# A recurrent two-score attention with a mixture of experts: eight score and state tiles of TensorE in one phase, block products into swapped halves, and the program laid out in a new order

## The edit

- Scores and states: PE issues the scores of tile s and the products with the state of tile s - 1 alternately, in two phases of eight matmuls (32 rows x 64 columns of the array each) instead of four phases of four.
- Swapped targets: the second half of the heads of from_block and from_state writes the other 64 rows of its bank, so that four 64 x 64 tiles of the array are used in turn instead of two. The projection of q1 (two small f32 matmuls), its rotation table and the copy of y (three pieces instead of one) undo the swap.
- The experts use one bank for both halves. ACT weighs both halves (before, DVE weighed one), and writes them with the expert innermost (wF is [P, C, E]), so the sum over experts reads consecutive elements.
- DVE computes the last product of the silu in one instruction; before, POOL took two.
- Most buffers are doubled; steps run from three tiles ahead to three behind; the loop takes tiles 8 to 27. On PE, from_block follows the increments, and the transposes of q2 and k2 precede the projection.

```diff
+AHEAD = 3
+BEHIND = 3
+LOOP = (8, 28)
...
-        wF = sb("wF", [P, E, C])
+        wF = two("wF", [P, C, E])
...
-        p_qk = p_tt = bank[0]
-        p_vl = bank[1]
+        p_qk = bank[0]
         p_ds = bank01[:, :, 0:GH * ZF]
-        p_f = [bank[2], bank[3]]
-        p_y = bank[6]
-        p_out = bank[3]
+        p_vl = p_y = p_out = bank[1]
+        p_f = bank[2]
+        p_tt = bank[3]
...
+            def score(at, c, gi, half, u):
+                p = c % 2
+                rows = slice(32 * (half * 2 + gi), 32 * (half * 2 + gi) + 32)
+                cols = slice(u * SUB, (u + 1) * SUB)
+                mm = pe.matmul(p_s2[half][cols, gi * GH * SUB:(gi + 1) * GH * SUB], k2T[p][rows, cols],
+                               q2Th[p][rows, :, cols], start=True, stop=True, skip_group_check=True)
...
+            def from_state(at, c, gi, half, u):
...
+                to = slice((u ^ half) * SUB, ((u ^ half) + 1) * SUB)
+                mm = pe.matmul(p_z[half][to, gi * GH * ZF:(gi + 1) * GH * ZF], q2T[c % 4][rows, cols], S[rows, :],
+                               start=(gi == 1), stop=True, skip_group_check=True)
...
+                for u in range(NSUB):
+                    for half in range(2):
+                        if exists(at):
+                            score(at, c, gi, half, u)
+                        if exists(old):
+                            from_state(old, co, 1 - gi, half, u)
...
+            def wait_for_increments(at, c):
                 pe.wait_ge(kv_ready, at(1))
...
+                if exists(after(at, 1)):
+                    for pair in range(2):
+                        pe.wait_ge(trig_ready[pair], at(2))
+                    pe.wait_ge(vl_ready, at(2))
...
+            def from_block(at, c):
                 for slot in range(HB):
...
                     for half in range(2):
+                        h = half * HB + slot
+                        for u in range(NSUB):
+                            rows = slice(u * SUB, (u + 1) * SUB)
+                            to = slice((u ^ half) * SUB, ((u ^ half) + 1) * SUB)
+                            mm = pe.matmul(p_z[half][to, slot * ZF:(slot + 1) * ZF], s2m[c % 2][rows, h, :],
+                                           kv[c % 4][rows, h * ZF:(h + 1) * ZF],
...
+            def step(at, c):
+                run(sum_y, at, c, -2)
+                run(experts_0, at, c, 0)
+                if exists(after(at, 0)) or exists(after(at, -1)):
+                    scores_and_states(after(at, 0), (c + 0) % NCH, 0)
+                run(values, at, c, 1)
+                if exists(after(at, 0)) or exists(after(at, -1)):
+                    scores_and_states(after(at, 0), (c + 0) % NCH, 1)
+                run(wait_for_increments, at, c, 0)
+                run(wait_for_block, at, c, -1)
+                run(transpose_x, at, c, 2)
+                run(increments, at, c, 0)
+                run(from_block, at, c, -1)
+                run(experts_1, at, c, 0)
+                run(project_out, at, c, -2)
+                run(transposes, at, c, 1)
+                run(project, at, c, 2)
             steps(pe, step)
...
+            def step(at, c):
+                run(copy_xT, at, c, 2)
+                run(mask_state, at, c, 0)
+                run(gates, at, c, 1)
+                run(half_tanh, at, c, -1)
+                run_split(copy_hi, at, c, 2)
...
+                run(weigh_1, at, c, 0)
+                run(front, at, c, 1)
+                run(copy_y, at, c, -1)
+                run(values, at, c, 2)
+                run(weigh_0, at, c, 1)
             steps(act, step)
...
-                nc.vector.tensor_reduce(f[c % 2][:, :], wF[:, :, :].rearrange("p e m -> p m e"), AX.X,
-                                        ALU.add).then_inc(f_ready, 1)
+                nc.vector.tensor_reduce(f[c % 2][:, :], wF[c % 2][:, :, :], AX.X, ALU.add).then_inc(f_ready, 1)
...
+            def step(at, c):
+                run(trig_0, at, c, 0)
+                run(weights, at, c, -1)
+                run(normalise, at, c, 1)
+                run(wait_for_logits, at, c, 0)
+                run(trig_1, at, c, 0)
+                run(largest, at, c, 0)
+                run(silu, at, c, -3)
...
+                run(mask_scores_1, at, c, -1)
+                run(choose_both, at, c, 0)
+                run_split(mask_xn, at, c, 1)
...
+                run(moments, at, c, 3)
+                run(times_q1_1, at, c, -2)
+                run(keep_chosen, at, c, 0)
+                run(times_q1_0, at, c, -2)
+                run(gate_out, at, c, -3)
+                run(denominator, at, c, 0)
+                run(mask_scores_0, at, c, -1)
+                run(wait_for_stats, at, c, 3)
+                run(inverse, at, c, 0)
+                run(variance, at, c, 3)
+                run(sum_experts, at, c, -1)
             steps(dve, step)
```

More of the change, by code:

```diff
@@ L63, in two, with four @@
             return [sb(f"{name}{i}", shape, dt) for i in range(2)]
+        def four(name, shape, dt=F32):
+            return [sb(f"{name}{i}", shape, dt) for i in range(4)]
         def sem(name):
@@ L79, in attention_moe_kernel @@
         x_sb = sb("x_sb", [P, N, C])
[L80 to L83, removed]
+        stats = two("stats", [P, 6])
+        mean_var = four("mean_var", [P, 2])
+        vare = two("vare", [P, 1])
+        rstd = two("rstd", [P, 1])
         xn = two("xn", [P, C])
-        xnT = two("xnT", [P, P])
+        xnT = four("xnT", [P, P])
         high_bits = sb("high_bits", [P, 1], U32)
-        xnT_bits = sb("xnT_bits", [P, P], U32)
-        xnT_hi = two("xnT_hi", [P, P], F32R)
-        xnT_lo = two("xnT_lo", [P, P], F32R)
+        xnT_bits = two("xnT_bits", [P, P], U32)
+        xnT_hi = four("xnT_hi", [P, P], F32R)
+        xnT_lo = four("xnT_lo", [P, P], F32R)
         w_bits = sb("w_bits", [P, NW, BANK], U32)
@@ L95, in attention_moe_kernel @@
         trig = sb("trig", [P, 2, 4 * C])
-        rot = two("rot", [P, 4 * C])
-        vl = two("vl", [P, C + E])
-        kv = two("kv", [P, H * ZF])
+        rot = four("rot", [P, 4 * C])
+        vl = four("vl", [P, C + E])
+        kv = four("kv", [P, H * ZF])
         k2T = two("k2T", [P, P])
-        q2T = two("q2T", [P, P])
+        q2T = four("q2T", [P, P])
         q2Th = two("q2Th", [P, GH, P])
         s2m = two("s2m", [P, H, SUB])
-        dS = two("dS", [P, NSUB, GH * ZF])
+        dS = four("dS", [P, NSUB, GH * ZF])
         S_lo = [sb(f"S_lo{c}", [P, GH * ZF]) for c in range(NCH)]
@@ L106, in attention_moe_kernel @@
         qZ = two("qZ", [P, H * ZF])
-        yT = sb("yT", [P, P])
-        wF = sb("wF", [P, E, C])
+        yT = two("yT", [P, P])
+        wF = two("wF", [P, C, E])
         f = two("f", [P, C])
         tanh_f = two("tanh_f", [P, C])
-        f_tanh = sb("f_tanh", [P, C])
         g = two("g", [P, C])
@@ L114, in attention_moe_kernel @@
         res = two("res", [P, C])
[L116 to L127, removed]
+        top = two("top", [P, 8])
+        idx = two("idx", [P, 8], U32)
+        logit_less_top = two("logit_less_top", [P, E])
+        exp_logit = two("exp_logit", [P, E])
+        exp_sum = two("exp_sum", [P, 1])
+        chosen_first = two("chosen_first", [P, E])
+        chosen = two("chosen", [P, E])
+        exp_chosen = two("exp_chosen", [P, E])
+        exp_chosen_sum = two("exp_chosen_sum", [P, 1])
+        denom = two("denom", [P, 1])
+        inv_denom = two("inv_denom", [P, 1])
+        wgt = two("wgt", [P, E])
         bank01 = ctx.enter_context(nc.psum_tensor("bank01", [P, 2, BANK], F32))
@@ L177, in steps, with peeled, value, after @@
         def steps(eng, step):
-            for i in range(NCH):
-                step(lambda k, s=1, i=i: s * i + k, i % NCH, first=i == 0, last=False)
-            with eng.Fori(1, B - 1) as b:
+            def peeled(s):
+                step(lambda k, m=1: m * s + k, s % NCH)
+            for s in range(-AHEAD, LOOP[0]):
+                peeled(s)
+            with eng.Fori(LOOP[0] // NCH, LOOP[1] // NCH) as b:
                 held = {}
[L188 to L191, removed]
+                def value(m, k):
+                    if (m, k) not in held:
+                        held[m, k] = eng.snap(b * (m * NCH) + k)
+                    return held[m, k]
                 for i in range(NCH):
-                    step(lambda k, s=1, i=i: value(s, s * i + k), i % NCH, first=False, last=False)
-            for i in range(N - NCH, N):
-                step(lambda k, s=1, i=i: s * i + k, i % NCH, first=False, last=i == N - 1)
+                    step(lambda k, m=1, i=i: value(m, m * i + k), i)
+            for s in range(LOOP[1], N + BEHIND):
+                peeled(s)
+        def after(at, d):
+            return lambda k, m=1: at(k + m * d, m)
         def is_peeled(at, low, high):
@@ L202, in exists, with run, run_split @@
         def exists(at):
-            return not is_peeled(at, N, N + NCH)
```

(185 more changed lines are left out.)

512 lines of the change are left out of this document (157 added, 355 removed).

## What the kernel has to compute

```python
xn = _layernorm(x, axis=-1)                      # x: 8 x 512 x 128, f32
# attention: 16 heads of 8; q1,k1,q2,k2,v = xn @ W.T, all but v rotated by position
s1 = jnp.einsum('bqhd,bkhd->bhqk', q1, k1)
s2 = jnp.einsum('bqhd,bkhd->bhqk', q2, k2)
pattern = jnp.where(causal, s1 / D * (s2 / D), 0.0)
y = jnp.einsum('bhqk,bkhd->bqhd', pattern, v).reshape(B, T, C)
s = y @ Wout.T
# experts: 8, the two best per row, weighted by their softmax
f = jnp.sum(x_sel * top_w[..., None], axis=2)
out = x + s * _silu(f)
```

## The kernel as it stood

| | before |
|---|---|
| median of 3 runs | 343.85 us (343.73 to 343.97) |
| profiled execution, its own time | 343.49 us |
| span of the profiled execution | 341.6 us |
| granted TensorE clock, mean | 0.998 |
| busy in the span: PE, DVE, ACT, POOL | 325.6, 285.0, 166.2, 230.2 us |
| chain that ended last: PE, ACT, DVE, POOL | 79%, 10%, 5%, 3% |

### Profiler output for the unedited kernel

One profiled execution on the slowest core, in us unless ns is written; L12 is line 12 of the kernel. 1 busy time (PEld: TensorE's weight loads), 2 busy tenths in 40 slices (PEclk: granted clock), 3 DMA queues, 4 the chain that ended last, 5 costly groups with the idle time before them and its releaser, 6 DMA issues.

```text
span 341.6 us, 11558 instructions
## 1 busy us (share of the span) xinstructions
PE 325.6 (95%) x4232; PEld 207.2 (61%) x4232; DVE 285.0 (83%) x799; ACT 166.2 (49%) x676; POOL 230.2 (67%) x373
## 2 busy tenths in 40 slices
PE   6999999999999999999999999999999999999994
PEld 3445465666666666656666666656666565675663
DVE  1769998898888988798897988889888898979873
ACT  2344545454554544455455455445545545454540
POOL 2456787587666877668766776768776687767652
PEclk9999999999999999999999999999999999999999
DMA  7600000000000000000000000000000000000000
GB/s 203 167 2 4 10 8 11 2 11 11 10 10 8 0 8 8 8 8 8 8 0 8 8 8 8 8 0 8 8 8 8 8 8 8 0 9 12 8 10 17
DMA packets 11443, 5.52 MB, mean 16 GB/s; under 512 B 1440, under 2 KB 11424, under 8 KB 11424
## 3 DMA queue, kind: packets, MB, share of 16 engines
q1 hardware_dynamic: 10592, 5.06, 5.6%
q10 hardware_dynamic: 832, 0.20, 0.3%
HBM read 3.16 MB, written 2.10 MB: 15 GB/s over the span
## 4 chain that ended last, share of the span: by engine, by line
PE 79%; ACT 10%; DVE 5%; POOL 3%; issue 2%; POOLq 0%; DVEq 0%
PE bank L369 13%; PE bank L411 10%; PE bank L425 10%; PE bank L383 9%; PE bank L289 7%; ACT q2Th L583 7%; PE bank L290 6%; PE bank L293 6%; PE bank L345 6%; DVE f L835 4%; PE bank L284 3%; PE bank L260 3%; PE bank L334 2%; PE bank L305 2%; ACT k2T L581 2%
## 5 line engine op out<-in xcount | busy, mean ns | idle before, releaser
L383 PEld LDWEIGHTS bank<-kv,s2m 64*64 64x64 f32 x2048 | 64.7, 134 | 16.2 <-issue 12.5
L383 PE MATMUL bank<-kv,s2m 64*64 64x64 f32 x2048 | 73.5, 221 | 0.0
L645 POOL TENSOR_TENSOR kv<-rot,vl 128x1024 f32<-128x1024 f32 x32 | 62.4, 1951 | 2.5
L835 DVE TENSOR_REDUCE f<-wF 128x128 f32<-128x1024 f32 x32 | 61.7, 1927 | 1.2 <-ACT wF L546 1.2
L771 DVE TENSOR_TENSOR trig<-bank,cst 128x512 f32<-128x512 f32 x64 | 41.2, 685 | 17.6 <-ACT vl L569 13.6
L369 PE MATMUL bank<-q2Th,k2T 32*64 32x256 f32 x512 | 52.2, 398 | 3.6 <-ACT q2Th L583 0.3
L855 DVE TENSOR_TENSOR s2m<-bank,cst 128x512 f32<-128x512 f32 x64 | 41.2, 685 | 16.8 <-PE bank L369 16.8
L868 DVE TENSOR_TENSOR qZ<-bank,rot 128x512 f32<-128x512 f32 x64 | 44.3, 693 | 7.6 <-PE bank L411 7.4
L637 POOL TENSOR_TENSOR rot<-trig 128x128 f32<-128x128 f32 x64 | 29.0, 453 | 27.6 <-DVE trig L771 27.6
L560 ACT ACTIVATE dS<-bank,cst 128x128 f32<-128x128 f32 (+1 forms) x128 | 34.8, 355 | 23.2 <-PE bank L345 23.2
L700 POOL TENSOR_TENSOR rstd<-vare,cst 128x1 f32<-128x1 f32 x32 | 20.7, 648 | 37.5 <-DVE vare L750 37.5
(11 more groups left out here) (77 smaller groups left out, 554.8 us busy)
## 6 DMA issues: line engine op xcount, KB each, us to landing
x_sb<-in_L_attn_x SPq DMA_DIRECT2D x8, 256.0 KB, 5.1
out<-res SPq DMA_DIRECT2D x32, 64.0 KB, 1.5
w_e<-in_L_ffn_We SPq DMA_DIRECT2D x1, 512.0 KB, 4.7
cst<-shape_consts SPq DMA_DIRECT2D x1, 134.5 KB, 2.4
w_raw<-in_L_attn_Wq SPq DMA_DIRECT2D x2, 64.0 KB, 3.1
w_raw<-in_L_attn_Wk ACTq DMA_DIRECT2D x1, 64.0 KB, 2.6
w_raw<-in_L_attn_Wv ACTq DMA_DIRECT2D x1, 64.0 KB, 3.1
w_raw<-in_L_attn_Wout ACTq DMA_DIRECT2D x2, 32.0 KB, 3.2
```

What stands on the lines that cost most here:

```text
L383: mm = pe.matmul(p_z[half][rows, slot * ZF:(slot + 1) * ZF], s2m[p][rows, half * HB + slot, :], kv[p][rows, h * ZF:(h + 1) * ZF], start=(s ...
L645: nc.gpsimd.tensor_tensor(kv[p][:, :].rearrange("p (h d i) -> p h d i", h=H, d=D), k1.unsqueeze(2).to_broadcast([P, H, D, D]), v.unsqueeze ...
L835: nc.vector.tensor_reduce(f[c % 2][:, :], wF[:, :, :].rearrange("p e m -> p m e"), AX.X, ALU.add).then_inc(f_ready, 1)
```

## Timing with the edit

The edit saved 5.7% of the run time.

The changed kernel takes 324.37 us (median of 4 runs, 321.84 to 325.41) against 343.79 us before (median of 4 runs); the ratio is 0.9426, 95% interval 0.937 to 0.9482. The forecast was 306 us with a range of 286 to 332. Where the runs of one kernel fall into two groups more than 1.5% apart, only the faster group is compared.

What follows compares the result with a forecast made beforehand. The prediction took a loop between PE and DVE as the bound: 6.3 us on DVE and 2.3 on PE make 8.6 us a tile, 275 us for 32; with 25 and 6 us at the ends, 306 us, range 286 to 332.

Steps and rivals of the forecast that it cites:

- 8.6 was forecast: Pitch of a steady tile: 8.6 us in place of 9.96, 275 us for 32 tiles.
- PE's own work: PE per tile: after savings on the phases and the block product, its work would allow about 8.4 us.
- The loop: Between PE and DVE: block product, times_q1, mask_scores_0, sum over experts, next tile's trig passes, increments; 8.6 us a tile.
- 6.3 us of DVE: DVE's part of the loop, with passes at 0.69 us and the reduction at 1.3; estimated 6.3 us.
- 2.3 us of PE: PE's part of the loop, with the block product at its estimate; 2.3 us.
- 1.6 was forecast: PE's block product on four tiles of the array: both halves together 1.6 us, between 1.08 and 2.16.
- the forecast's own savings: PE per tile: 0.86 us from the phases of scores and states, 0.56 us from the block product.
- The two phases of eight matmuls: PE's scores and states: four phases of 0.59 us become two of 0.75 each, saving 0.86 us a tile.
- The start and the end: Time outside the 32 tiles: 25 us, plus perhaps 6 for three steps ahead and behind; 31 us.

Runs made afterwards that it cites:

- run 64: Not a follow-up run: "run" is a verb here; four 64 x 64 tiles of the array in turn execute 64 f32 matmul instructions in 1.16 us.

## Looking back

### Why the direction was right, and why the tile took 9.3 us where 8.6 was forecast

- **The main cause of the gain.** Before, a tile took 10.02 us on the mean, and PE's own work for the most part set it (79% of the chain that ended last). The change cut PE's block product from 2.16 to 1.16 us on four tiles of the array, halved the number of PE's phases of scores and states, and cut DVE's sum over experts from 1.93 to 1.18 us, reading consecutive elements. An undisturbed tile, in which POOL does not hold up DVE's denominator of the expert weights, then takes 8.6 us. Two paths of nearly the same length set it: a loop between PE and DVE (block product, products with q1, sum over experts, trig passes, increments), and PE's own work from the block product to the values v, with ACT's copy of v and DVE's last trig pass behind it. With the old layout of the sum's input alone put back, the one run took 346.15 us, the whole gain and a little more; undisturbed tiles took 9.1 us there, and nine block products ran at the lower clock in place of five. With the block product on two tiles of the array at a time again, in the kernel with the denominator moved (307.55 us), it took 1.91 us and the kernel 327.14 us with the second half of the heads first. With the first half first the kernel took 346.17 us, but there POOL held another instruction of DVE in 12 tiles, so the 19.6 us of the first order are nearer to what the block itself is worth. Both parts were not put back together, so how far the two gains add up is not shown.
- **The loop was the right bound; that its size came out was partly luck.** The forecast put 6.3 us of DVE and 2.3 us of PE into the loop, 8.6 in all, and undisturbed tiles take 8.57 to 8.70 us. In its terms errors cancel: DVE from the first product with q1 to the last trig pass takes 6.0 us (179.25 to 185.24); PE's transpose of x, increments and block take 2.07 us, with the block at 1.16 where 1.6 was forecast; and 0.5 us lies between the end of the trig pass and PE's next matmul, which the forecast left out. PE's own work was put at 8.4 us (the forecast's own savings give 8.5). The second path, which ends within 0.2 us of the loop, was not in it.
- **The step that failed: DVE's small instructions were taken at the price they had before.** The forecast's 6.3 us for DVE held no wait for POOL. The mean tile was 9.31 us. The denominator of the expert weights, one element per partition with two inputs in SBUF, took 0.16 us in every tile before, where POOL was not at kv (its outer product of k1 and v) at that time. In the new order it stands right behind the start of POOL's kv (1.95 us) in about every second tile, and ends only when kv ends (the hold): 1.17 us. With only the denominator and its reciprocal moved behind the sum over experts, the kernel took 307.55 us in place of 324.37, within 2 us of the forecast.
- **What the hold set off.** PE waits 1.6 us for a trig pass behind a held denominator, and in some of these tiles the granted clock falls from 1.0 to 0.5; the next block product then takes up to 1.98 us in place of 1.16 and the tile about 10.5 us, with a further hold by kv in each of the five (of the denominator or of the product of the chosen weights). With filling matmuls in PE's idle time the clock stayed at 1.0 from 60 to 260 us and the kernel took 317.25 us, with tiles of 8.6 and 9.4. So of the 16.8 us that the move of the denominator gave back, about 7 go with the falls of the clock and about 10 with the hold of the denominator, as these medians have it.
- **Which instructions are held.** Two whose inputs are both in SBUF, the denominator and the product of the chosen weights (0.17 us before, 0.5 in most tiles after, while POOL adds states), end with POOL's instruction. The reduction, with one SBUF input, and the products of PSUM with SBUF (0.69 us) keep their times beside kv. The Trainium skill, "SBUF — State Buffer", section "Who interferes with whom", says this as a rule: a VectorE instruction with two SBUF inputs and a GpSimd instruction that reads SBUF exclude each other, and the later one waits until the other has ended. The trace agrees with it: the denominator's end at 163.49 (162.32 + 1.17) stands beside kv's at 163.48 (161.53 + 1.95).
- **The two phases of eight matmuls** were forecast to save 0.86 us a tile. Their size was right (two of about 0.6 us in place of four of 0.59), but they lie in PE's idle time: with four phases put back, the held tiles stayed at 9.4 us, the others grew from 8.6 to 9.0, and the kernel took 326.3 us (325.62 and 326.99) in place of 324.37, a difference within the spread of the runs.
- **The start and the end** were forecast at 31 us, 25 as before and 6 for the steps that run further ahead and behind. The profiled execution of 321.84 us less 32 tiles of 9.31 leaves 24, about what it was before (343.49 less 32 times 10.02 is 23). Three steps ahead and behind cost hardly anything; why is not shown. This took off 7 us of the 23 that the longer tile added, so the error in the time is smaller than the error in the tile, and that is luck.

### What to carry to other kernels

When a change lets two engines overlap in a new way, ask for each VectorE instruction with two SBUF inputs what GpSimd runs beside it: its price is then what is left of GpSimd's instruction, however small it is itself. A shift of the order anywhere can start or end such a hold: with the block product half by half, another small product of DVE was held. An instruction that grew sevenfold between two profiles, with shortest and longest far apart, is found quickest by laying its end beside the ends on the other engine. And a part that is shortened counts only by its place in the paths that set the pitch: 0.74 us in the sum over experts was worth about 0.5 us in an undisturbed tile and 22 us in all, with what it set off, while about 0.9 us of PE's phases was worth some 2 us in all, less than the spread of the runs. Idle time of an engine takes in longer work only if no result that others wait for comes between that work and the idle time.

### What the runs showed of the hardware

Four 64 x 64 tiles of the array in turn run 64 f32 matmul instructions in 1.16 us, two tiles at a time in 1.91 us, and eight 32 x 64 tiles run a phase of 16 in about 0.6 us, as long as four tiles run a phase of 8. The granted clock fell between stretches of steady work: before the fall at 94 us PE had waited 1.6 us for DVE, and from 60 to 260 us the mean was 0.97. With small matmuls in these waits it stayed at 1.00. The length of the last wait alone does not tell a fall: after waits of 1.60 and 1.78 us, ahead of 167.74 and 177.18, the next block products kept their 1.16 us, and with four phases put back the clock fell after waits of 0.91 to 0.94 us.

A VectorE instruction with two inputs in SBUF ended with GpSimd's: the denominator took 0.14 us ahead of kv and 1.17 us behind its start, while the reduction with one SBUF input took 1.18 us beside kv as elsewhere.
